# A causal convolution in three sums of even and odd chunks instead of two halves, with x read once and filter rows copied 16 times

## The diff under test

With chunks numbered 0 to 7, x and the outputs are kept in the order even chunks, then odd ones. Per channel three sums over four chunks each take the place of the two halves. `middle` convolves the even filter chunks (`toe_f`) with `pairs` = even + odd chunk of x, into the first half of y; ScalarE copies that to the second half. `evens` adds the negated odd chunks of x times filter differences of one kind, and `odds` the even chunks times differences of the other (`toe_g`, differences of neighbouring 128-tap chunks). The differences are made with the tables, so a filter row has 34 blocks of 64 taps in place of 16. A row is written once, copied 16 times in DRAM, and a tile's 128 partitions are read in 16 blocks of 8, each from its own copy; the even tiles in pieces of 128 x 512 bytes. x is read once, into four buffers. GpSimd makes `pairs`, ScalarE and VectorE split them, and ScalarE takes over the weights' multiplication. The special schedule of the last group is gone. The diff, cut to its core:

```diff
+COPIES, STEP = 16, P // 16
...
-ROW = P + L
+ORDER = tuple(range(0, NC, 2)) + tuple(range(1, NC, 2))
+NK = 2 * NA + 2
+ROW = P + NK * NI
+STEPS = 11
...
-        filters = nc.dram_tensor("filters", [H * 2, ROW], F32, kind="Internal").ap()
-        toeplitz = bass.AP(filters.tensor, filters.offset + 1, [[2 * ROW, H], [1, P], [ROW, 2], [1, L]])
...
+        rows_made = nc.dram_tensor("rows_made", [UNROLL * 4, ROW], F32, kind="Internal").ap()
+        filters = nc.dram_tensor("filters", [COPIES, UNROLL * 4, ROW], F32, kind="Internal").ap()
+        def toeplitz(k, j, part, at, cols):
+            row = 4 * (k % UNROLL) + 2 * j + part
+            return bass.AP(filters.tensor, filters.offset + row * ROW + at,
+                           [[UNROLL * 4 * ROW - STEP, COPIES], [-1, STEP], [1, cols]])
+        us = [sb(f"us{i}", [P, NC, 2, B]) for i in range(4)]
         u_hi = [sb(f"u_hi{i}", [P, NC, 2, B], F32R) for i in range(2)]
         u_lo = [sb(f"u_lo{i}", [P, NC, 2, B], F32R) for i in range(2)]
-        toe = [sb(f"toe{i}", [P, 2, L], F32R) for i in range(4)]
+        pairs = [sb(f"pairs{i}", [P, HALF, B]) for i in range(2)]
+        s_hi = [sb(f"s_hi{i}", [P, HALF, B], F32R) for i in range(2)]
+        s_lo = [sb(f"s_lo{i}", [P, HALF, B], F32R) for i in range(2)]
+        toe_f = [sb(f"toe_f{i}", [P, 2, HALF, P], F32R) for i in range(2)]
+        toe_g = [sb(f"toe_g{i}", [P, 2, NC, P], F32R) for i in range(4)]
...
+            def write_filter(g, k):
                 sp.wait_ge(k_lo_ready, g + 1)
...
+                rows = slice(4 * (k % UNROLL), 4 * (k % UNROLL) + 4)
+                sp.dma_start(rows_made[rows, P:ROW].rearrange("r (a i) -> a r i", a=NK),
+                             k_parts[:, :, :, :].bitcast(F32).rearrange("a s t i -> a (s t) i")).then_inc(row_written, 16)
+            def copy_filter(g, k):
+                at, size = 4 * (k % UNROLL) * ROW, 4 * ROW
+                sp.wait_ge(row_written, 16 * g + 16)
+                sp.dma_start(bass.AP(filters.tensor, filters.offset + at, [[UNROLL * 4 * ROW, COPIES], [1, size]]),
+                             bass.AP(rows_made.tensor, rows_made.offset + at, [[0, COPIES], [1, size]]))\
+                  .then_inc(filter_written, 16)
+            def load_evens(g, k, j):
+                if not (isinstance(g, int) and g == 0):
+                    sp.wait_ge(middle_done, 2 * g + j - 1)
+                sp.wait_ge(filter_written, 16 * g + 16)
+                for c in range(HALF):
+                    early = isinstance(g, int) and g == 0 and j == 0 and c == 0
+                    for part in range(2):
+                        sp.dma_start(toe_f[j][:, part, c, :].bitcast(F32), toeplitz(k, j, part, P + 2 * P * c, P))\
+                          .then_inc(first_loaded if early else f_loaded[j], 16)
+            def load_steps(g, k, j):
+                slot = (2 * k + j) % 4
+                if not (isinstance(g, int) and g < 2):
+                    sp.wait_ge(odd_done, 2 * g + j - 3)
+                sp.wait_ge(filter_written, 16 * g + 16)
+                for part in range(2):
+                    sp.dma_start(toe_g[slot][:, part, :, :].rearrange("p c i -> p (c i)").bitcast(F32),
+                                 toeplitz(k, j, part, 2 * P + L, L)).then_inc(g_loaded[slot], 16)
+            def load_x(g, k):
+                sp.wait_ge(final, 2 * g - 6)
+                sp.dma_start(us[k % 4][:, :, :, :], x[g]).then_inc(x_loaded[k % 4], 16)
+            def store(g, k):
+                sp.wait_ge(final, 2 * g + 2)
+                sp.dma_start(out[g], zs[k % 4][:, :, :, :].rearrange("p c j b -> p (c j b)"))\
+                  .then_inc(out_stored[k % 4], 16)
...
             def group(g, it, k):
+                if there(g + 1):
+                    load_steps(g + 1, k + 1, 1)
                 if there(g + 2):
...
+                    write_filter(g + 2, k + 2)
+                    if isinstance(g, int) and g < 2:
+                        sp.dma_start(us[g + 2][:, :, :, :], x[g + 2]).then_inc(x_loaded[g + 2], 16)
+                    else:
+                        load_x(g + 2, k + 2)
+                    copy_filter(g + 2, k + 2)
+                    load_evens(g + 2, k + 2, 0)
+                    load_steps(g + 2, k + 2, 0)
+                if there(g - 2):
+                    store(g - 2, k - 2)
+                if there(g + 2):
+                    load_evens(g + 2, k + 2, 1)
+            run(sp, group, G + 1)
...
+                nc.gpsimd.tensor_tensor(zs[k % 4][:, cs, :, :], zs[k % 4][:, cs, :, :], us[k % 4][:, cs, :, :],
                                         ALU.add).then_inc(final, 1)
+            def add_pairs(g, it, k, j):
+                pool.wait_ge(x_loaded[k % 4], loads(it, k))
+                if not (isinstance(g, int) and g == 0):
+                    pool.wait_ge(s_lo_ready[j], g)
+                nc.gpsimd.tensor_tensor(pairs[j][:, :, :], us[k % 4][:, 0:HALF, j, :],
+                                        us[k % 4][:, HALF:NC, j, :], ALU.add).then_inc(s_ready[j], 1)
...
+                if there(g - 3):
+                    residual(g - 3, it, k - 3, 0)
+                if there(g) and not (isinstance(g, int) and g == 0):
+                    add_pairs(g, it, k, 0)
+                    add_pairs(g, it, k, 1)
+                if there(g - 3):
+                    residual(g - 3, it, k - 3, 1)
+            run(pool, group, G + 3)
...
+            def split(g, it, k, j):
+                act.wait_ge(x_loaded[k % 4], loads(it, k))
                 if not (isinstance(g, int) and g < 2):
-                    act.wait_ge(conv_half, 4 * g - 4)
-                nc.scalar.activation(u_hi[k % 2][:, :, :, :], us[k % 2][:, :, :, :], ACT.Copy)\
-                  .then_inc(u_hi_ready, 1)
+                    act.wait_ge(odd_done, 2 * g + j - 3)
+                nc.scalar.activation(u_hi[k % 2][:, 0:HALF, j, :], us[k % 4][:, 0:HALF, j, :], ACT.Copy)
+                nc.scalar.activation(u_hi[k % 2][:, HALF:NC, j, :], us[k % 4][:, HALF:NC, j, :], ACT.Copy, scale=-1.0)\
+                  .then_inc(u_hi_ready[j], 1)
+            def split_pairs(g, j):
+                act.wait_ge(s_ready[j], g + 1)
+                if not (isinstance(g, int) and g == 0):
+                    act.wait_ge(middle_done, 2 * g + j - 1)
+                nc.scalar.activation(s_hi[j][:, :, :], pairs[j][:, :, :], ACT.Copy)\
+                  .then_inc(s_hi_ready[j], 1)
+            def copy_middle(g, j):
+                act.wait_ge(middle_done, 2 * g + j + 1)
+                if isinstance(g, int) and g == 0:
+                    act.wait_ge(idle_done, 1)
+                else:
+                    act.wait_ge(z_half, 4 * g + 2 * j - 2)
+                nc.scalar.activation(y[j][:, HALF:NC, :], y[j][:, 0:HALF, :], ACT.Copy).then_inc(copied, 1)
+            def scale_weights(g):
+                act.wait_ge(kept_step, 2 * g + 2)
+                if not (isinstance(g, int) and g == 0):
+                    act.wait_ge(weight_mm, g)
+                for j in range(2):
+                    ins = nc.scalar.activation(weight2[:, j, :, :], kept[:, j, :].unsqueeze(1).broadcast_to([P, 2, E]),
+                                               ACT.Copy, scale=rsum[:, j:j + 1])
+                ins.then_inc(weights_ready, 1)
...
+                nc.vector.tensor_tensor(tab_w[:, c0:c1, NA + 4:NK + 2], tab_w[:, c0:c1, 2:2 + NA],
+                                        tab_w[:, c0:c1, 0:NA], ALU.subtract).then_inc(done, 1)
...
+            def split(g, k, j):
+                dve.wait_ge(u_hi_ready[j], g + 1)
+                lo, hi = u_lo[k % 2][:, :, j, :], u_hi[k % 2][:, :, j, :].bitcast(F32)
+                nc.vector.tensor_tensor(lo[:, 0:HALF, :], us[k % 4][:, 0:HALF, j, :], hi[:, 0:HALF, :], ALU.subtract)
+                nc.vector.scalar_tensor_tensor(lo[:, HALF:NC, :], us[k % 4][:, HALF:NC, j, :], -1.0, hi[:, HALF:NC, :],
+                                               ALU.mult, ALU.subtract).then_inc(u_lo_ready[j], 1)
+            def split_pairs(g, j):
+                dve.wait_ge(s_hi_ready[j], g + 1)
+                nc.vector.tensor_tensor(s_lo[j][:, :, :], pairs[j][:, :, :], s_hi[j][:, :, :].bitcast(F32),
+                                        ALU.subtract).then_inc(s_lo_ready[j], 1)
...
-                dve.wait_ge(conv_half, 4 * g + 2 * j + half + 1)
-                nc.vector.tensor_tensor(zs[k][:, cs, j, :], y[j][:, cs, :], mask[:, cs, :], ALU.mult)\
+                    dve.wait_ge(out_stored[k % 4], 16 * (it + k // UNROLL))
+                dve.wait_ge(odd_done if half else even_done, 2 * g + j + 1)
...
                 tables_next = there(g + UNROLL - k)
+                if there(g) and not (isinstance(g, int) and g == 0):
+                    split_pairs(g, 0)
+                if there(g - 1):
+                    masked(g - 1, it, k - 1, 1, 0)
+                if there(g + 1):
+                    if not (isinstance(g, int) and g == 0):
```

(173 more changed lines are left out.)

361 lines of the change are left out of this document (90 added, 271 removed).

## The computation

```python
def _L0_cond_ref(u, log_dt, C, log_A_real, A_imag, D, length):      # u is x: B, H, L = 128, 64, 1024
    dt = jnp.exp(log_dt)
    Cc = C[..., 0] + 1j * C[..., 1]
    A = -jnp.exp(log_A_real) + 1j * A_imag
    dtA = A * dt[:, None]
    Ct = Cc * (jnp.exp(dtA) - 1.0) / A
    K = 2.0 * jnp.einsum('hn,hnl->hl', Ct, jnp.exp(dtA[:, :, None] * jnp.arange(Lq))).real
    y = irfft(rfft(u, n=2 * Lq) * rfft(K, n=2 * Lq)[None], n=2 * Lq)[..., :Lq]   # causal convolution along L
    y = y + u * D[:, None]
    return y * (jnp.arange(Lq)[None, :] < length[:, None])[:, None, :]

def _L0_ffn_ref(hidden_states, router_weight, router_bias, expert_bias):    # E = 64 experts, the best 8 kept
    logits = jnp.einsum('th,eh->te', flat, router_weight) + router_bias
    scores = jax.nn.softmax(logits, axis=-1)
    topk_w, topk_idx = jax.lax.top_k(scores, 8)
    w_dense = zeros((T, E)).at[arange(T)[:, None], topk_idx].add(topk_w)
    return flat * topk_w.sum(-1, keepdims=True) + jnp.einsum('te,eh->th', w_dense, expert_bias)

x = x + _L0_ffn_ref(_L0_cond_ref(x, ...), ...)
```

## Baseline

| what | before |
|---|---|
| time, median of 3 runs | 624.56 us (624.45 to 624.6) |
| the profiled execution's own time | 624.58 us |
| its span | 622.8 us |
| TensorE matmuls busy (PE) | 593.9 us, 95% |
| VectorE busy (DVE) | 526.0 us, 84% |
| GpSimd busy (POOL) | 204.8 us, 33% |
| ScalarE busy (ACT) | 156.0 us, 25% |
| chain of waits: convolution matmuls (`y`, L956) | 66% |
| DMA queue | 169.56 MB, 72.3% of 16 engines' span |
| mean granted TensorE clock | 0.997 |

### Its profile

One profiled execution on the slowest core, in us unless ns is written; L12 is line 12 of the kernel. 1 busy time (PEld: TensorE's weight loads), 2 busy tenths in 40 slices (PEclk: granted clock), 3 DMA queues, 4 the chain that ended last, 5 costly groups with the idle time before them and its releaser, 6 DMA issues.

```text
span 622.8 us, 10520 instructions
## 1 busy us (share of the span) xinstructions
PE 593.9 (95%) x3675; PEld 492.3 (79%) x3675; DVE 526.0 (84%) x932; ACT 156.0 (25%) x304; POOL 204.8 (33%) x114
## 2 busy tenths in 40 slices
PE   0699999999999999999999999999999999999996
PEld 0478888888888888888888888888888888888884
DVE  7895987899798988889878997989878998777875
ACT  4123322142202422213221431124222132222010
POOL 2250335313632135333253136421253332222334
PEclk9999999999999999999999999999999999999998
DMA  6477757787977777787777788767678877775943
GB/s 216 148 259 270 271 174 253 299 315 318 334 288 263 268 266 298 312 337 276 265 266 267 299 317 335 270 265 267 265 301 325 327 269 267 269 275 233 376 148 136
DMA packets 35940, 169.80 MB, mean 273 GB/s; under 512 B 5842, under 2 KB 6866, under 8 KB 23762
## 3 DMA queue, kind: packets, MB, share of 16 engines
q1 hardware_dynamic: 35922, 169.56, 72.3%
HBM read 135.40 MB, written 34.14 MB: 272 GB/s over the span
## 4 chain that ended last, share of the span: by engine, by line
PE 91%; DVE 6%; POOL 1%; issue 0%; DMA 0%; ACT 0%; DVEq 0%
PE y L956 66%; PE bank_t L970 9%; PE bias_p L1013 5%; PE bias_p L1015 5%; PE bank_s L921 2%; PE bank_s L1000 2%; PE bank_t L979 1%; PE bank_t L989 1%; DVE cx L516 1%; POOL ph_lo L318 1%; DVE ph L533 1%; DVE ph_int L531 1%; DVE mask L823 0%; DVE cx L510 0%; POOL ph L321 0%
## 5 line engine op out<-in xcount | busy, mean ns | idle before, releaser
L956 PE MATMUL y<-u_hi,toe 128*128 128x512 f32 (+3 forms) x1536 | 413.2, 345 | 0.9 <-DMA toe<-filters 0.9
L956 PEld LDWEIGHTS y<-u_hi,toe 128*128 128x128 f32 x1536 | 270.0, 189 | 27.2 <-DMA toe<-filters 1.3
L332 POOL TENSOR_TENSOR zs<-zs,xs 128x1024 f32<-128x1024 f32 x62 | 149.4, 2410 | 382.1 <-DVE zs L757 371.8
L956 PE MATMUL y<-u_lo,toe 128*128 128x512 f32 (+3 forms) x768 | 264.8, 353 | 0.0
L956 PEld LDWEIGHTS y<-u_lo,toe 128*128 128x128 f32 x768 | 144.8, 189 | 16.2
L699 DVE TENSOR_TENSOR zs<-y,mask 128x512 f32<-128x512 f32 x128 | 87.8, 687 | 71.8 <-PE y L956 71.8
L689 DVE TENSOR_TENSOR u_lo<-us,u_hi 128x2048 fp32r<-128x2048 f32 x32 | 76.4, 2387 | 0.0
L757 DVE TENSOR_TENSOR zs<-zs,bias_p 128x1024 f32<-128x1024 f32 x62 | 75.4, 1216 | 1.1
L748 DVE TENSOR_TENSOR zs<-zs,bank_s 128x1024 f32<-128x1024 f32 x62 | 74.9, 1209 | 0.5 <-PE bank_s L1000 0.5
L734 DVE TENSOR_TENSOR weight<-kept,rsum 128x256 f32<-128x256 f32 x31 | 73.6, 2375 | 1.1
L462 ACT ACTIVATE escore<-token,neg_max 128x64 f32<-128x64 f32 x62 | 21.2, 343 | 196.9 <-DVE neg_max L717 196.9
(11 more groups left out here) (131 smaller groups left out, 391.4 us busy)
## 6 DMA issues: line engine op xcount, KB each, us to landing
toe<-filters SPq DMA_DIRECT2D x63, 1024.0 KB, 7.3
us<-in_x_rev SPq DMA_DIRECT2D x32, 1024.0 KB, 13.7
xs<-in_x SPq DMA_DIRECT2D x32, 1024.0 KB, 11.9
out_dram<-zs SPq DMA_DIRECT2D x31, 1024.0 KB, 10.3
out_dram<-zs SPq DMA_DIRECT2D x2, 512.0 KB, 2.7
ebt<-in_expert_bias SPq DMA_DIRECT2D x1, 512.0 KB, 5.2
filters<-k_parts SPq DMA_DIRECT2D x32, 16.0 KB, 1.5
toe<-filters SPq DMA_DIRECT2D x1, 512.0 KB, 5.2
```

Source lines behind the costliest of these rows:

```text
L332: nc.gpsimd.tensor_tensor(zs[k % 4][:, cs, :, :], zs[k % 4][:, cs, :, :], xs[k % 2][:, cs, :, :], ALU.add).then_inc(final, 1)
L956: ins = nc.tensor.matmul(y[j][:, lo:hi, :], toe[slot][:, part, d * P:(d + 1) * P], u[:, lo - d:hi - d, j, :], start=(n == 0), stop=(n == l ...
```

## On the chip

Slower: a run takes 40.5% more time than it did.

| what | before | after |
|---|---|---|
| time, median (runs) | 624.58 us (4) | 877.8 us (4; 873.9 to 880.04) |
| ratio to before, 95% interval | | 1.405 (1.399 to 1.411) |
| the profiled execution's own time, its span | 624.58 us, 622.8 us | 879.56 us, 877.7 us |
| first convolution matmul starts | 25.9 us | 33.15 us |
| from there to the last one's end | 582.8 us, 18.2 us a group | 817.3 us, 25.5 us a group |

Of the 254.9 us by which the span grew, 234.5 us lie in the 32 groups, 7.2 us in the head and 13.1 us in the tail.

What follows compares the result with a forecast made beforehand. TensorE was taken to bound the kernel: about 56 us off, 4 us for the head and 9 us for the tail gave near 580 us; 20 us for groups above TensorE's floor made 600 us, range 572 to 645 us.

Steps and rivals of the forecast that it cites:

- TensorE's gain: In each channel's convolution on TensorE: narrower matmuls take 0.9 us off each of 64 channels, about 56 us.
- the DMA term: On the DMA queue per group: 5.9 MB at 377 GB/s, 15.6 us with no gap, while standing behind row and copy latencies.
- TensorE's floor: TensorE's time per group, about 16.4 us after 18.2; the group was expected near 17.1 us, 0.6 to 0.7 above.
- The named way to the other side: In group loads: slow 512-byte even-tile pieces and the in-order queue, x gated by stores, 19 us a group, 658 us; slower 0.26.
- VectorE: the sign: On VectorE per group, 16.4 us before: loses the 2.4 us weight multiply, gains some 1.6 us of remainders and a split.
- Head and tail: Outside the groups: longer way to first tiles, about 4 us; loss of the hand-interleaved last group, about 9 us.

## Looking back

### Why the prediction was wrong

The forecast was 600 us, with 71% for faster; the kernel took 877.8 us against 624.58.

**The main cause.** Filter row, copies and tiles pass one after the other through one in-order queue, and SyncE, the engine that issues them, sits out every step: 6.4 us until the row has landed behind earlier transfers, 3.9 us for the copies, 14.2 us for 20 tile issues in 16 blocks of 8 partitions; 25.75 us from one group's row write to the next. Without copies, and with tiles read straight from the written row in a plain shape (each partition one tap later than the last), the kernel took 658.1 us: 219.7 of the 253.2 us are gone. With the block reading kept and only the copies left out it took 758.8 us, so the copies are worth 119.0 us and the shape 100.7 us. Copies that nothing waits for cost only 25.1 us on top of 658.1, so most of their price is the wait (some 94 us, if the parts add up; SyncE's own waits for them were 118.6 us). No run kept every transfer and changed only the order in the queue, or issued from a second engine, so that the order makes the waits is read from the trace and not tried.

**TensorE's gain: right in size, but not cashed in.** The forecast put a sum of twelve matmuls at 1.86 us, three of them a channel, and so 0.9 us less per channel, 56 us in all. A sum took 1.91 us at full clock, three 5.73 us; before, a channel's 36 matmuls took 6.6 to 6.8 us (319 to 335 us of its trace). But TensorE waited for even tiles (idle up to 5.7 us at a time, 135 us in all), and the first sum after such a wait took 3.70 us at a granted clock of 0.50. The lost clock (0.857 on average) follows from the waits: with the copies left out and the tiles read plainly it was 0.974.

**The step that failed: the DMA term.** The forecast took 5.9 MB a group at 377 GB/s, 15.6 us, and priced "the queue stands behind row and copy latencies" together with VectorE's load at 0.6 to 0.7 us over TensorE's floor, for a group of 17.1 us. The waits for row and copies alone make 39% of the chain of 877.7 us, 10.7 us a group. They can't hide behind the tiles, because the tiles of that group are what is issued after them, and the row itself queues behind the tiles before it. SyncE's issue time had no term at all: 24 transfers a group instead of 6, at 0.6 us and more for each of the 20 of tiles. The rate did not hold either: 189.01 MB in 73.2% of 877.7 us are 294 GB/s, 20.1 us of DMA work a group, more than the whole group that was forecast. It was 317 GB/s (16.8 us a group) without copies and with plain reading.

**The named way to the other side was half right.** It foresaw slow 512-byte pieces and the in-order queue, with 19 us a group and 658 us. The in-order queue it was, at 25.5 us a group; x's load, whose gate it named, held SyncE at no time. The pieces did not set the period: with all 512-byte pieces left, but no copies and two issues per channel's even tiles, the kernel took 644.4 us. There the DMA engines moved 329 GB/s, less than the forecast's 377, but their 16.1 us a group stayed below the 18.1 us from one row write to the next. Cutting those issues with copies and waits left gave only 72 us (805.6 us): the row then took 8.8 us instead of 6.4, and later issues took longer in the fuller queue.

**VectorE: the sign was wrong.** The forecast took 2.4 us a group off and put 1.6 us on. VectorE's busy time rose from 526.0 to 569.1 us, 1.3 us a group: the removed multiply had mostly been a wait for GpSimd, and that wait moved to other instructions, chiefly `neg_max`, which works on two numbers per partition (0.17 us before, 1.35 us mean after), and the remainder subtractions of x (0.90 to 0.93 us mean, up to 2.31, where 0.68 is usual). With no copies and fewer issues the kernel took 644.4 us, 20 us over before, and VectorE led the chain of waits with 39%; with GpSimd's last addition of x then cut to one column in 128 it took 608.3 us, a change that also lets stores and loads of x start earlier. The Trainium skill, page "SBUF — State Buffer", section "Summary: rules for kernel authors", says that when GpSimd runs beside a VectorE instruction with two SBUF inputs or in a two-port mode, the second to issue blocks until the first is done; the trace agrees (a `neg_max` of 1.60 us ended within 0.02 us of GpSimd's addition).

**Head and tail** were put at 4 and 9 us more; they measured 7.2 and 13.1 us more. That is small beside the 234.5 us by which the 32 groups grew.

### What to carry to other kernels

When a change puts a write, a copy and many small reads in DRAM in the place of one write and one read, lay the row out on the one queue that issues them: count the issues, multiply by what one costs in the trace for that shape, and add each wait that the queue's order can't hide. A DMA queue that is busy for 73%, as here, can still be the bound, if its engines drain while the issuer waits and stand idle while it issues. When an instruction that mostly waited for another engine is removed, look for who will wait there next before booking its time as a gain.

### What the runs showed of the hardware that was not expected

- An issue on SyncE's queue took 0.43 us (median) for a row read with each partition one element later than the last, and 0.60 us for the same row read in 16 blocks of 8 partitions with a step back inside each; 128 pieces of 512 bytes and of 4 KB cost the same, and so did 512 plain pieces in three dimensions (0.43 us). The Trainium skill, page "DMA: Bandwidth & Descriptors", section "Issuing engines are not separate DMA queues", calls the time to initiate a DMA usually small relative to the DMA itself; for 64 KB transfers in this trace it was longer than the DMA engines' work on them (0.64 us from one to the next, DMA engines 14 to 42% busy meanwhile).
- A row write of 34 KB let the copy start 2.1 us after its issue in the empty queue of the head (24.0 to 26.1 us), and 6.4 us after it in the middle of the kernel, behind 1 MB of tiles issued just before. With no copies and fewer issues, where SyncE had issued nothing for 7 us, tiles could be read 2.1 us after a row write in the middle of the kernel too (407.08 to 409.16 us).
- One row read in 16 blocks of 8 partitions kept the DMA engines busy for 658 us with 170 MB (259 GB/s); read plainly, the same 170 MB took 537 us (317 GB/s).
